# Gates of the first layer after the scan, column sums three groups earlier, the mixed channel tile convolved once

### Which function is being tuned?

```python
# both layers (K = 4 directions, 192 inner channels, 16 states, 6 step channels)
xz = x @ in_proj_w.T
xc, z = split(xz, 2, axis=-1)
xc = silu(depthwise_conv3x3(xc, conv_w) + conv_b)
xs = stack([rows(xc), columns(xc), reversed(rows(xc)), reversed(columns(xc))], axis=1)
dts, Bs, Cs = split(einsum('bkdl,kcd->bkcl', xs, x_proj_w), [6, 22], axis=2)
delta = softplus(einsum('bkrl,kdr->bkdl', dts, dt_proj_w) + dt_proj_b)
def step(h, inp):
    u_t, d_t, B_t, C_t = inp
    h = exp(d_t[..., None] * A) * h + (d_t * u_t)[..., None] * B_t[:, :, None, :]
    return h, einsum('bkdn,bkn->bkd', h, C_t)
y = merge of the four directions, each with + Ds * xs
# layer 0:  y = y * silu(z);  x = x + y @ out_proj_w.T + t(y) * s(t)     (side branch t)
# layer 1:  x = x + (norm(y) * silu(z)) @ out_proj_w.T
# both:     x = x + W2q(relu(W1q(norm(x))))                              (rounded weights and sums)
```

### What was edited?

Six things are altered.

1. Tile 1 is convolved once. The lower lanes take rows 0 to 23 and the upper lanes rows 24 to 47, with a row of overlap, so that TensorE does three strips of eight rows in both halves of the lanes and VectorE none. ScalarE's SiLU then writes each strip to four places in place of two. The projection takes the tiles in the order 0, 1, 2 and not 0, 2, 1.
2. The SiLU of the gates in layer 0 moves from group 6 of the scan to its end. VectorE's three gate products out of PSUM become plain copies on ScalarE inside the scan and one product over all 2304 tokens behind it.
3. The column sums of tile 2 are added in the groups of the last pass but one, and not in those of the last.
4. In those groups one state less is turned.
5. The sums of tile 1's column half are written in row order as they leave PSUM, so that their merge reads rows.
6. VectorE, and not ScalarE, copies the second half of the feed-forward result, and the last strip of the convolution is cut in two around the last feed-forward matmuls.

```diff
+PART = H // 2
+TURNED_LAST = (2, 4, 6, 9, 10, 15)
 def turned(it):
     g = it // NS
-    return it % NS in (TURNED[group(g)[2]] if g > 0 else TURNED_FIRST)
+    return it % NS in (TURNED_FIRST if g == 0 else TURNED_LAST if NG - 2 * NC <= g < NG - NC else TURNED[group(g)[2]])
...
-GATES_AT = 2 * NC
+SPLIT_2 = 4
...
+        parts = view(DD + PAD, (PART + 2) * PADW).rearrange("p (r c) -> p r c", c=PADW)
+        y_rows = arena[:, Y + 2 * L:Y + 3 * L]
# TensorE: front, conv_strip, merge_columns, add_state, tail
                 for h in range(2):
+                    x_proj(U_XA + h, h, (1,))
+                for h in range(2):
                     x_proj(U_XA + h, h, (2,))
-                for h in range(2):
-                    x_proj(U_XA + h, h, (1,))
...
-                    mm = pe.matmul(conv_part[g % 2], conv_diag[tap], pad[1][:, r:r + SEGROWS, dx:dx + W], start=(tap == 0), stop=(tap == 8),
+                    mm = pe.matmul(conv_part[g % 2], conv_diag[tap], parts[:, r:r + SEGROWS, dx:dx + W], start=(tap == 0), stop=(tap == 8),
...
-                    mm = pe.matmul(pre_part[0:DB, h, :], ident[:, DB:P], by_column(u[1])[:, r:r + SEGROWS, :],
-                                   start=False, stop=True)
+                    mm = pe.matmul(pre_part[0:DB, h, :], ident[DB:P, DB:P], y_rows[DB:P, at:at + SEG], start=False, stop=True)
...
-                if p == 1 and j == 0 and n == 10:
+                if p == 0 and j == 0 and n == 10:
                     for h in range(2):
                         r = (2 * c + h) * SEGROWS
                         pe.matmul(y_part[:, h, :], ident, by_column(u[2])[:, r:r + SEGROWS, :], start=False, stop=False)
...
-                        conv_strip(1, h + 1, range(9))
+                        conv_strip(1, h + 1, range(9 if h == 0 else SPLIT_2))
...
-                    conv_strip(1, 3, range(9))
+                    conv_strip(1, 2, range(SPLIT_2, 9))
# ScalarE: front, planes, fill_pad, scan, move_sums, tail
             def front(layer):
+                planes(0, 2)
                 bias = wcol("conv_b")
                 act.activation(u[2].rearrange("p (c r) -> p c r", r=H), conv.rearrange("p (r c) -> p c r", c=W),
                                ACT.Silu, bias=bias[:, 0:1]).then_inc(sem["u_ready"], 1)
-                for g in (2, 3):
-                    planes(0, g)
-                act.wait_ge(sem["conv_tap"], v("conv_tap", 18))
-                of_planes(SPLIT1, H - SPLIT1, conv1)
...
-                act.wait_ge(sem["conv_full"], v("conv_full", 4 * at + g + 1))
-                of_planes(g * SEGROWS, SEGROWS, conv_part[g % 2])
+                act.wait_ge(sem["conv_full"], v("conv_full", 3 * at + g + 1))
                 bias = wcol("conv_b")
+                for part, lanes in enumerate((lower, upper)):
+                    r = part * PART + g * SEGROWS
+                    source = conv_part[g % 2][lanes, :]
+                    act.activation(u[1][lower, r * W:(r + SEGROWS) * W], source, ACT.Silu, bias=bias[lanes, 1:2])
+                    i = act.activation(by_column(u[1])[upper, r:r + SEGROWS, :], source.rearrange("p (r c) -> p r c", c=W),
+                                       ACT.Silu, bias=bias[lanes, 1:2])
+                i.then_inc(sem["planes_ready"], 1)
...
+                    lanes, other = (lower, upper) if h == 0 else (upper, lower)
+                    act.copy(parts[lanes, 1:1 + PART, 1:1 + W].rearrange("p (g r) c -> p g r c", g=3),
+                             segs(n)[lanes, :, :].rearrange("p g (r c) -> p g r c", c=W))
+                    act.copy(parts[other, h * (PART + 1), 1:1 + W],
+                             segs(n)[other, 2 * (1 - h), (1 - h) * (SEG - W):(1 - h) * (SEG - W) + W]).then_inc(sem["pad_filled"], 1)
...
-                        if At.layer == 0 and g == GATES_AT:
-                            gates()
-                            nc.scalar.preload_act_table_set("natural_log_exp_and_others")
-                        if At.layer == 1 and 0 <= g - FIRST_MERGE < NC:
+                        if 0 <= g - FIRST_MERGE < NC:
                             move_merged(g - FIRST_MERGE)
...
-                act.copy(halves(chunk(ysum if p == 0 else u[j], c)), y_part).then_inc(sem["y_moved"], 1)
+                if p == 1 and j == 1:
+                    act.copy(halves(chunk(u[1], c))[lower, :, :], y_part[lower, :, :])
+                    cols = y_rows[upper, :].rearrange("p (r c) -> p c r", c=W)[:, 2 * c * SEGROWS:2 * (c + 1) * SEGROWS, :]
+                    act.copy(cols.rearrange("p (g c) r -> p g c r", g=2), y_part[upper, :, :].rearrange("p g (c r) -> p g c r", r=H))\
+                        .then_inc(sem["y_moved"], 1)
+                else:
+                    act.copy(halves(chunk(ysum if p == 0 else u[j], c)), y_part).then_inc(sem["y_moved"], 1)
             def tail(layer, more):
                 if layer == 0:
-                    move_sums(NG - 1)
+                    gates()
                     branch(more)
...
# VectorE: scan, gate_sums, tail
-                    if At.layer == 0 and n == STEP_AT["gate"] and 0 <= g - FIRST_MERGE < NC:
-                        gate_merged(g - FIRST_MERGE)
...
                 dve.wait_ge(sem["sz_ready"], v("sz_ready", 2))
+                dve.wait_ge(sem["merge_taken"], v("merge_taken", NC))
+                dve.tensor_tensor(yg[1], yg[1], sz[1][0:DB, :], ALU.mult).then_inc(sem["y_gated"], 1)
                 dve.wait_ge(sem["y_moved"], v("y_moved", NG - 1))
...
-            def gate_merged(c):
-
-                dve.wait_ge(sem["sz_ready"], v("sz_ready", 2))
-                dve.wait_ge(sem["merge_ready"], v("merge_ready", c + 1))
-                dve.tensor_tensor(halves(chunk(yg[1], c)), pre_part[0:DB, :, :], halves(chunk(sz[1][0:DB, :], c)), ALU.mult)\
-                    .then_inc(sem["merge_taken"], 1)
...
                         first_tile(1, range(tap, tap + 1))
                         for n in ROUNDED_AT.get(tap, ()):
                             rounded(n)
-                    last_planes(1)
...
+                if more:
+                    k = U_Q[layer] + 9
+                    full(k)
+                    dve.wait_ge(sem["y_q16"], v("y_q16", 1))
+                    dve.tensor_copy(y16[:, 9:14, :], tok(k)[0])
+                    dve.tensor_copy(y16[:, 14:18, :], tok(k)[1]).then_inc(sem["y_q16"], 1)
```

More of the change, by code:

```diff
@@ L119 @@
 STEP_AT = dict(pre=1, taken=5, exp=5, plus=6, log=7, less=7, lost=6, log1p=7, relu=9,
-               times=10, du=15, keep=1, sums=5, second=8, third=11, gate=12, turn_b=11, keep_b=13, copy_c=9)
+               times=10, du=15, keep=1, sums=5, second=8, third=11, turn_b=11, keep_b=13, copy_c=9)
 STRIP_0 = {1: (0,), 2: (1,), 3: (2,), 4: (3,), 5: range(4, 9)}
+SPLIT_2 = 4
 ROUNDED_AT = {5: (0, 1, 2), 7: (3, 4, 5)}
@@ L154 @@
     "x_kept": 16, "unit_full": (26, 24),
-    "xT_full": 5, "xT_ready": 5, "in_full": 4, "pad_cleared": 1, "pad_filled": 4, "conv_full": 4, "conv_tap": 18, "u_ready": 2, "planes_ready": 5,
+    "xT_full": 5, "xT_ready": 5, "in_full": 4, "pad_cleared": 1, "pad_filled": 4, "conv_full": 3, "conv_tap": 9, "u_ready": 2, "planes_ready": 3,
     "xa_copied": 2, "c_ready": NC, "c_copied": NC, "c_stored": 16 * NC, "st_moved0": 16 * 6, "st_moved1": 16 * 6,
@@ L163 @@
     "duT_full": NG, "duT_ready": NG, "bT_full": PAIRS + 1, "bT_ready": PAIRS + 1, "scanned": NIT, "hc_ready": NIT, "y_summed": NIT,
-    "y_moved": (NG - 1, NG), "y_gated": (2, 0),
+    "y_moved": (NG - 1, NG), "y_gated": (3, 0),
     "z_ready": len(Z_UNITS), "z_copied": len(Z_UNITS), "sz_ready": 2, "merge_ready": NC, "merge_taken": NC, "gated": (0, 6),
@@ L248, in metaformer @@
         sq = view(SC + TT * DM, TT * DM).rearrange("p (i d) -> p i d", d=DM)
-        pad = [view(DD + k * PAD, PAD).rearrange("p (r c) -> p r c", c=PADW) for k in range(2)]
+        pad = view(DD, PAD).rearrange("p (r c) -> p r c", c=PADW)
+        parts = view(DD + PAD, (PART + 2) * PADW).rearrange("p (r c) -> p r c", c=PADW)
+        lower, upper = slice(0, DB), slice(DB, P)
         conv = view(DD + 2 * PAD, L)
-        conv1 = view(DD + 2 * PAD + L, L - 4 * SEG)
         diag = view(SC + 2 * TT * DM, 9 * P).rearrange("p (t c) -> p t c", c=P)
@@ L649, in x_proj @@
                         if g == 0 and j == 1:
-                            pe.wait_ge(sem["planes_ready"], v("planes_ready", 5))
+                            pe.wait_ge(sem["planes_ready"], v("planes_ready", 3))
                         elif g == 0:
@@ L653, in x_proj @@
                         mm = pe.matmul(segs(k)[:, g, :], w[:, j, :],
-                                       u[j][:, h * HALF + g * SEG:h * HALF + (g + 1) * SEG], start=(j == 0), stop=(j == 1))
-                    if g == 2 and 1 in tiles:
+                                       u[j][:, h * HALF + g * SEG:h * HALF + (g + 1) * SEG], start=(j == 0), stop=(j == 2))
+                    if g == 2 and 2 in tiles:
                         mm.then_inc(sem["unit_full"], 1)
@@ L687, in conv_strip @@
```

(38 more changed lines are left out.)

7 lines of the change are left out of this document (1 added, 6 removed).

### What did one profiled run look like?

One profiled execution on the slowest core, in us unless ns is written; L12 is line 12 of the kernel. 1 busy time (PEld: TensorE's weight loads), 2 busy tenths in 40 slices (PEclk: granted clock), 3 DMA queues, 4 the chain that ended last, 5 costly groups with the idle time before them and its releaser, 6 DMA issues.

```text
span 26114.6 us, 381945 instructions
## 1 busy us (share of the span) xinstructions
PE 24103.6 (92%) x95328; PEld 13330.2 (51%) x95328; DVE 24585.9 (94%) x17625; ACT 22109.2 (85%) x50283; POOL 20746.8 (79%) x11892
## 2 busy tenths in 40 slices
PE   8999999999999999999989999999999999999998
PEld 4555555555555555555545555555555555555554
DVE  9999999999999999999989999999999999999999
ACT  8888988889888888889878888888988888988888
POOL 7777977788777977778768987778987778977778
PEclk9999999999999999999999999999999999999999
DMA  4444544444444544445444544444544444544444
GB/s 155 132 135 132 172 133 133 133 149 154 133 136 132 169 135 134 135 139 164 129 125 144 164 154 145 146 145 144 171 148 144 145 146 143 173 145 145 147 144 149
DMA packets 1419233, 3790.03 MB, mean 145 GB/s; under 512 B 205888, under 2 KB 206016, under 8 KB 1416384
## 3 DMA queue, kind: packets, MB, share of 16 engines
q1 hardware_dynamic: 1416768, 3762.72, 46.1%
HBM read 3686.39 MB, written 47.19 MB: 143 GB/s over the span
## 4 chain that ended last, share of the span: by engine, by line
PE 29%; DVE 26%; issue 25%; ACT 13%; POOL 4%; DMA 2%; DVEq 1%; SPq 0%; ACTq 0%; POOLq 0%
DVE arena L1506 11%; PE ps L813 11%; DVE ps L1501 10%; ACT arena L1246 5%; POOL arena L1646 3%; ACT arena L1180 3%; DVE arena L572 3%; PE ps L691 3%; PE ps L781 3%; PE ps L1021 2%; DMA arena<-c_rows 2%; PE ps L801 2%; PE ps L653 1%; PE ps L638 1%; PE ps L823 1%
## 5 line engine op out<-in xcount | busy, mean ns | idle before, releaser
L1646 POOL TENSOR_TENSOR arena<-arena 128x768 f32<-128x768 f32 x9216 | 16574.4, 1825 | 1406.1 <-DVE arena L1506 1090.0
L813 PE MATMUL ps<-arena,consts 128*128 128x384 f32 x36864 | 13640.4, 493 | 183.8 <-ACT arena L1280 169.7
L1506 DVE TENSOR_TENSOR_SCAN arena<-arena,carry,ps 128x768 f32<-128x768 f32 x6144 | 10902.1, 1804 | 357.3 <-PE ps L781 198.5
L1180 ACT ACTIVATE arena<-arena,An 128x768 f32<-128x768 f32 x9216 | 8458.9, 930 | 1436.1 <-POOL arena L1646 1431.0
L813 PEld LDWEIGHTS ps<-arena,consts 128*128 128x128 f32 x36864 | 6313.1, 191 | 3951.2 <-issue 486.3
L1506 DVE TENSOR_TENSOR_SCAN arena<-arena,ps 128x768 f32<-128x768 f32 x3072 | 5273.0, 1745 | 264.4 <-PE ps L781 150.3
L1501 DVE TENSOR_TENSOR ps<-ps,arena 128x768 f32<-128x768 f32 x5600 | 5281.6, 943 | 160.0 <-PE ps L801 157.0
L781 PE MATMUL ps<-consts,arena 128*128 128x128 f32 x21696 | 3055.8, 277 | 946.3 <-DVE arena L1506 750.0
L1246 ACT ACTIVATE arena<-arena 128x64 f32<-128x64 f32 (+1 forms) x13824 | 3907.9, 365 | 20.3
L1246 ACT ACTIVATE arena<-arena,bT 128x64 f32<-128x64 f32 (+1 forms) x13440 | 3813.8, 367 | 20.4
L781 PEld LDWEIGHTS ps<-consts,arena 128*128 128x128 f32 x21696 | 2482.8, 141 | 2613.2 <-issue 1425.6
(11 more groups left out here) (180 smaller groups left out, 19274.6 us busy)
## 6 DMA issues: line engine op xcount, KB each, us to landing
arena<-c_rows SPq DMA_DIRECT2D x6144, 384.0 KB, 3.8
arena<-c_rows SPq DMA_DIRECT2D x6144, 192.0 KB, 3.6
arena<-x SPq DMA_DIRECT2D x32, 864.0 KB, 7.1
arena<-arena SPq DMA_DIRECT2D x384, 72.0 KB, 2.4
arena<-mid SPq DMA_DIRECT2D x32, 864.0 KB, 6.4
c_rows<-arena SPq DMA_DIRECT2D x96, 192.0 KB, 3.1
mid<-arena SPq DMA_DIRECT2D x16, 864.0 KB, 3.9
out<-arena SPq DMA_DIRECT2D x16, 864.0 KB, 3.9
```

Source lines behind the costliest of these rows:

```text
L813: mm = pe.matmul(y_part[:, h, :], ident, hC[it % NH][:, h * SEG:(h + 1) * SEG], start=(n == 0), stop=(n == NS - 1))
L1180: act.activation(state_at[it % NW], delta[g % 2], ACT.Exp, scale=An[:, slot(s) * NS + n:slot(s) * NS + n + 1]).then_inc(sem["da_ready"], 1)
L1506: dve.tensor_tensor_scan(a[:, ::back], a[:, ::back], slots[it % 2][:, ::back], 0.0 if k == 0 else carry[:, n:n + 1], ALU.mult, ALU.add).th ...
L1646: pool.tensor_tensor(hC[it % NH], state_at[it % NW], Csb[b], ALU.mult).then_inc(sem["hc_ready"], 1)
```

### How long did it take before?

| | before |
|---|---|
| median of 3 runs | 26110.75 us (26106.58 to 26113.38) |
| profiled execution: its time, its span | 26116.4 us, 26114.6 us |
| VectorE busy | 24585.9 us, 94% |
| TensorE (matmul) busy | 24103.6 us, 92% |
| ScalarE busy | 22109.2 us, 85% |
| GpSimd busy | 20746.8 us, 79% |
| mean granted TensorE clock | 0.983 of full speed |
| 9216 scans of 128x768 on VectorE | 16175.1 us busy, 621.7 us idle ahead of them |
| 5600 products of 128x768 on VectorE (states not turned) | 5281.6 us busy, 160.0 us idle ahead of them |

### Faster or slower?

Change in run time: -0.97%.

The changed kernel takes 25857.54 us (median of 4 runs, 25848.22 to 25862.49), against 26112.07 us (4 runs, 26106.58 to 26115.54) before. The ratio is 0.9903 with a 95% interval of 0.9891 to 0.9915, so 254.5 us or 0.97% are saved. The forecast of 25875 us was 17 us off.

The account below looks back on a forecast made before the run. VectorE, 94% busy, was taken to bound the scan. Boundaries 158, gates 116, additional products -45, two-part move -25, merge and column sums +30 gave 234 us saved: 25875 us predicted, range 25790 to 25985 us.

Parts of the forecast that it names:

- The boundary: Between two images' scans: without VectorE's tile 1 taps the projection's last third starts 5.1 us earlier, 158 us over 31 boundaries.
- The gates: Layer 0's scan: two VectorE stalls (2.53 and 1.98 us) and three 0.92 us products go, 7.3 us an image, 116 us.
- The long product behind the scan: End of layer 0's scan: the new gate product of about 2.6 us fits into VectorE's 3.3 us wait there.
- The additional products: Scan: three more VectorE products an image cost up to 2.8 us, 90 us in all; half counted, a 45 us loss.
- the column sums: Scan: moving them off the fullest groups gives back, together with the cheaper merge, some 30 us.
- The two-part move of tile 1's sums: Scan: the move holds PSUM some 1.5 us longer in three groups, counted as a loss of 25 us.
- a gain from the merge: Scan: the cheaper merge of tile 1's sums gives back, together with the moved column sums, some 30 us.
- The slower outcome named in the forecast: Scan: ScalarE's moves cost 144 us, additional products 90, only 45 us gained: about 26300 us; chance of slower 0.02.

### Why the forecast came out right, and which of its terms did not

The measured gain of 254.5 us (forecast: 234) has three causes of about the same size, each shown by undoing it alone in the changed kernel. Here the scan of an image is counted in 18 groups of 16 states, and the boundary is what lies between the last scan of an image and the first of the next.

| undone alone | lost by the medians, us | lost in the groups and boundaries that the part touches, us |
|---|---|---|
| ScalarE's SiLU of the gates behind layer 0's scan, with the gate products | 104 | 98 |
| the mixed tile (tile 1) convolved once, with half of the feed-forward copy moved to VectorE | 121 | 93 |
| column sums in groups 12 to 14, one state less turned there | 109 | 78 |
| tile 1's sums written in row order | -15 | -13 |
| sum | 318 | 256 |

The right column adds up to the measured gain. Of the 60 us that the left one has too much, 28 are the 7 us in each row by which the kernel before was slower in the first series of runs. Groups 0 to 5 were 22 us longer in all with the convolution put back, and the boundaries 19 us with the column sums late; why, stays open for the first, and for half of the second. One overlap of two parts can be seen: taking the gates out of group 6 was worth 4.3 us there between the kernels before and after (3.57 measured, and the 0.72 us that the two-part move adds in layer 1's group 6), and 5.46 in the changed kernel.

**The boundary, forecast at 5.1 us at each of 31, 158 us in all.** The forecast took off each boundary what the last third of the projection would start earlier. The mechanism was right, and the size too large. It isn't VectorE's 9 us that count but the chain behind it: before, the projection's last third waited for ScalarE's SiLU of VectorE's rows. With the change the projection runs as one gapless block of 36 matmuls in 11.88 us, and starts its last third 10.7 us after VectorE's convolution of tile 0 (forecast: 10.2). That piece of the boundary gave 4.42 us in layer 0 and only 2.84 in layer 1, whose boundary had not been looked at and was shorter before (17.84 against 19.45 us). The step that was missed stands ahead of it. Four SiLU pieces for a strip in place of two keep ScalarE from the feed-forward ReLUs, VectorE waits for these between the steps of tile 0's convolution, and this takes 1.2 us (layer 0) and 0.7 us (layer 1) longer. With two convolutions put back the boundaries were 3.8 and 2.4 us longer, 93 us in all where 158 were forecast.

**The gates, forecast at 116 us.** The forecast counted two stalls of VectorE behind ScalarE's SiLU and table loads in the scan, and three gate products. The total was right within some 20 us (98 by the stretches, 104 by the medians), but not its split. The forecast had 4.5 us of stall and 2.8 us of products in the scan, with nothing paid behind it. The stall is worth 5.5 us in the changed kernel, and the products 1.85 us. The long product behind the scan, taken to fit into VectorE's wait of 3.3 us, holds up GpSimd's last product, for which TensorE's last sums and the last gate wait: that product ended 3.31 us after the last scan before and 4.34 after, and the way from the last scan to the last gate grew from 5.92 to 6.94 us. With the SiLUs alone put back and the products left behind the scan, the kernel lost as much (109 us) as with both put back (104 us). The move of the products is worth nothing; the move of the SiLUs is all of it.

**The additional products, forecast as a loss of 45 us, and the column sums, part of a gain of 30 us.** In a turned state TensorE transposes a product of ScalarE; in one that isn't, VectorE does a product of 0.94 us. Here the forecast had the wrong sign, and this is its largest error: together they gained some 80 us (78 in groups 12 to 17, 109 by the medians), where the forecast had a loss. It priced the groups by VectorE, which is 94% busy over the span, and gave the move of the column sums, 2.7 us of TensorE's time in a group, almost nothing. But the groups differ. In group 15, the first of the last three, TensorE was busy for 36.5 of 38.15 us and VectorE idle for 2.9, of which 2.1 in one scan that waited for TensorE right behind the column sums. Without them these groups became 2.2 us shorter each. In group 12 TensorE had 3.5 us free, and groups 12 to 14 grew by 1.4 us each. The product that VectorE does in place of a turned state's six transposes is part of that exchange and no price on top: with seven states turned there VectorE was busy for 0.97 us less in a group, and group 12 took 0.10 us longer, because a scan then waited 1.27 us for the transposes where it had waited 0.17. Whether the column sums at another step of the last groups would have gained as much was not tried.

**The two-part move of tile 1's sums, forecast at 25 us against a gain from the merge.** With the change ScalarE takes these sums out of PSUM in two copies, one of them written in row order, so that the later merge reads rows. The move costs 2.9 us in an image, about 93 us over 32, not 25; the merge in row order gives back 2.6 us. The term was too small by nearly four times. The copy with a stride holds both ScalarE (1466 ns against 784 for as many elements) and the PSUM that TensorE needs: in groups 4 to 6 of the first image TensorE's sums of the states waited 4.2 us for it. Undone, the kernel took 25835 us, 270 us less than the kernel before in those runs. By the medians this is 15 us more than the whole change saved and within their intervals, by the groups it is 13 us: the one part of the change that isn't worth having, by a small amount.

So the time came out 17 us from the forecast by errors that cancel, which is luck: by the stretches the boundary was 65 us too high and the gates 18, while the products and column sums, taken for a small loss, are worth 80 us or more.

The slower outcome named in the forecast needed ScalarE's moves and the additional products to cost their whole length. The first of these did come near (2.9 of 4.5 us an image), the second cost nothing.

### What carries over to other kernels?

Where two engines are both over 90% busy, read the busy times by stretch before pricing a move: the same matmuls cost most of their length in the stretches of one kind (here 2.2 of 2.7 us) and less in those of the other (1.4 us, with a product of VectorE added), and the mean over the span shows neither. A stop of 6.7 us in a helping engine costs what the work that it had done ahead doesn't cover, here 5.5 us: there are six decay tiles, but when the stop began only one more scan had its decay ready. Behind the scan, where that engine is idle, the stop costs nothing that can be seen. And a strided write saved later in a strided read is an exchange, to be priced on both sides.

### What did the runs show of the hardware?

VectorE and GpSimd exclude each other where both work from SBUF, the on-chip memory other than PSUM, alone. A product of two such operands over 128x1536 took 1731 ns when it began first, and GpSimd's 128x768 instruction that began 0.16 us after it took 3.23 us in place of 1.83. With a product of 64x2304 ahead of it, the same product took 3346 ns, since GpSimd's instruction got in between. The scan's own products, which have one operand in PSUM, take 943 ns beside a GpSimd that is busy for 79% of the span, and a product of 128x768 with one operand in PSUM takes 944 ns in the changed kernel too. The Trainium skill, "SBUF — State Buffer", section "Who interferes with whom", says that a VectorE instruction with two inputs in SBUF contends with a GpSimd instruction that reads SBUF, and calls the contention for the ports that they share an exclusive lock. These traces agree.

A stride of 48 float32 elements nearly doubles a copy on ScalarE: 64x768 elements take 1466 ns written with it and 784 ns without. On TensorE a matmul that reads 384 columns with that stride takes 812 to 818 ns, against 486 to 508 without (means of groups of matmuls that overlap).

A table load stands in the trace with 1.28 us, and ScalarE's next instruction begins right behind it (at 1194.52 after a load from 1193.22), so the two that a change of functions and back needs cost 2.6 us here. The Trainium skill, "ScalarE: Activation LUTs", section "What ACT_TABLE_LOAD costs", gives about 1283 ns for the load, which agrees, and a drain of 1380 ns on top, which doesn't show at these places.
